# Attention with a gated side branch on one core: another order of the PSUM banks, and a closing chain in halves

### Which function is being tuned?

```python
xn = layernorm(x)
a  = layernorm(xn) * ln_g + ln_b
q, k, v = split(a @ w_qkv + b_qkv)                  # 16 heads x 8
s  = q @ k.T * hd**-0.5 + rel_bias[i - j]           # 512 x 512 for each head
att = softmax(s) @ v
y  = x + (att @ w_out + b_out) \
       + sigmoid(xr @ W_r.T) * (relu(xk @ W_k.T)**2 @ W_v.T)
# xr, xk: xn mixed with the xn of the token before
```

### What was edited?

`bank(tile)` was `tile % 3`, with tile 63 in bank 1. So tile 63 used the bank of tile 61 and tile 1 of the next batch that of tile 63, two tiles behind; the others were three or four behind. Now a ring of banks is built in which each tile takes the bank of three tiles before, but for two named tiles that take that of two before: 6 and 38 for maxima, 46 and 54 for scores. The ring closes over 64 tiles.

In the last batch the scores from tile 40 on rotate over six banks, the three of the scores and the three of the maxima. The closing chain (last copy of `av_ps`, its transposes, reciprocal and product, transposes back, copy, output product, addition, store) is done in two halves of 256 tokens, each stage in banks of its own.

```diff
-def bank(tile):
-    return 1 if tile == 4 * STEPS - 1 else tile % 3
-
-def since_bank(tile):
+def ring(early):
+    banks = [0, 1, 2]
+    for tile in range(3, 4 * STEPS):
+        banks.append(banks[-2] if tile in early else 3 - banks[-1] - banks[-2])
+    return tuple(banks)
+
+MAX_BANKS = ring((6, 38))
+SCORE_BANKS = ring((46, 54))
+
+def since(banks, tile):
     back = 1
-    while bank((tile - back) % (4 * STEPS)) != bank(tile):
+    while banks[(tile - back) % (4 * STEPS)] != banks[tile]:
         back += 1
     return back
+
+DRAIN = 4 * (STEPS - LEAD)
+DRAIN_BANKS = tuple(n for t in (3, 2, 1) for n in (SCORE_BANKS[DRAIN - t], 3 + MAX_BANKS[4 * STEPS - t]))
+
+def drain_bank(tile):
+    return DRAIN_BANKS[(tile - DRAIN) % len(DRAIN_BANKS)]
...
+        def score_ps(tile, b):
+            if isinstance(b, int) and b == B - 1 and tile >= DRAIN:
+                n = drain_bank(tile)
+                return sc_ps[:, n, :] if n < 3 else max_ps[:, n - 3, :]
+            return sc_ps[:, SCORE_BANKS[tile], :]
... (sync)
-            store(B - 1)
-            sp.wait_ge(y_stored, 16 * B)
+            for h in range(2):
+                sp.wait_ge(tail_y_ready, h + 1)
+                blocks = slice(2 * h, 2 * h + 2)
+                sp.dma_start(out[B - 1].rearrange("(j p) c -> p j c", p=P)[:, blocks], y_sb[:, blocks]).then_inc(y_stored, 16)
+            sp.wait_ge(y_stored, 16 * (B + 1))
... (tensor, max_tile_of)
-                free = n - since_bank(tile) + 1
+                free = n - since(MAX_BANKS, tile) + 1
... (tensor, score_tile_of)
-                free = n - since_bank(4 * s + i) + 1
-                if positive(free):
-                    pe.wait_ge(probs_ready, free)
+                tile = 4 * s + i
+                if not isinstance(b, int) or b < B - 1 or tile < DRAIN:
+                    free = n - since(SCORE_BANKS, tile) + 1
+                    if positive(free):
+                        pe.wait_ge(probs_ready, free)
+                elif tile >= DRAIN + len(DRAIN_BANKS):
+                    pe.wait_ge(probs_ready, n - len(DRAIN_BANKS) + 1)
+                elif drain_bank(tile) < 3:
+                    last = max(t for t in range(DRAIN) if SCORE_BANKS[t] == drain_bank(tile))
+                    pe.wait_ge(probs_ready, b * 4 * STEPS + last + 1)
+                else:
+                    last = max(t for t in range(4 * STEPS) if MAX_BANKS[t] == drain_bank(tile) - 3)
+                    pe.wait_ge(rows_maxed, b * 4 * STEPS + last + 1)
... (tensor, the end)
-            for name in ("o3", "onT", "out"):
-                use(name, B - 1)
+            halves = [slice(2 * h, 2 * h + 2) for h in range(2)]
+            for h, blocks in enumerate(halves):
+                pe.wait_ge(tail_raw_ready, h + 1)
+                for n, j in enumerate(range(TB)[blocks]):
+                    last = nc.tensor.transpose(max_ps[:, h, n * P:(n + 1) * P], o_raw[:, j * P:(j + 1) * P], idf[:, :])
+                last.then_inc(tail_made, 1)
+            pe.wait_ge(o_n_ready, 3)
+            for h, blocks in enumerate(halves):
+                pe.wait_ge(tail_n_ready, h + 1)
+                for n, j in enumerate(range(TB)[blocks]):
+                    last = nc.tensor.transpose(sc_ps[:, h, n * P:(n + 1) * P], o_n[:, j, :], idf[:, :])
+                last.then_inc(tail_onT_made, 1)
+            for h, (blocks, of) in enumerate(zip(halves, (max_ps[:, 2, :], sc_ps[:, 2, :]))):
+                pe.wait_ge(tail_oT_ready, h + 1)
+                for n, j in enumerate(range(TB)[blocks]):
+                    last = nc.tensor.matmul(of[:, n * P:(n + 1) * P], oT[:, j * P:(j + 1) * P], w_sb[:, W_O, :],
+                                            start=True, stop=True)
+                last.then_inc(tail_out_made, 1)
... (scalar: copies of o_raw and oT in two halves; vector: reciprocal, product and addition in two halves)
```

More of the change, by code:

```diff
@@ L199, in build @@
         o_made = sem("o_made")
-        onT_made = sem("onT_made")
         out_made = sem("out_made")
@@ L250, in build @@
         waited = sem("waited")
+        tail_raw_ready = sem("tail_raw_ready")
+        tail_made = sem("tail_made")
+        tail_rsum_ready = sem("tail_rsum_ready")
+        tail_n_ready = sem("tail_n_ready")
+        tail_onT_made = sem("tail_onT_made")
+        tail_oT_ready = sem("tail_oT_ready")
+        tail_out_made = sem("tail_out_made")
+        tail_y_ready = sem("tail_y_ready")
         block = ctx.enter_context(nc.Block())
@@ L475, in take_bank @@
                         done = {"xnT": xnT_ready, "xaT": xaT_ready, "v": v_staged, "r": th_ready, "kf": relu_ready,
-                                "kv": kv_read, "onT": oT_ready, "out": y_ready}[before]
+                                "kv": kv_read, "out": y_ready}[before]
                     pe.wait_ge(done, count)
@@ L533, in use @@
                                         idf[:, :]).then_inc(m_made, 1)
-                elif name == "onT":
-                    pe.wait_ge(o_n_ready, 4)
-                    transposes(o_n[:, :, :].rearrange(flat), onT_made)
                 elif name == "out":
@@ L557, in max_tile_of @@
                 part = rows_of(head, KMAX)
-                nc.tensor.matmul(max_ps[:, bank(tile), :], Q[part, head // 2, i * P:(i + 1) * P], K[part, head // 2, :],
+                nc.tensor.matmul(max_ps[:, MAX_BANKS[tile], :], Q[part, head // 2, i * P:(i + 1) * P], K[part, head // 2, :],
                                  start=True, stop=True).then_inc(max_tile, 1)
@@ L566, in score_tile_of @@
                     pe.wait_ge(m_loaded[g], 32 * (b + 1))
-                free = n - since_bank(4 * s + i) + 1
-                if positive(free):
-                    pe.wait_ge(probs_ready, free)
+                tile = 4 * s + i
[11 more added lines that the diff above has]
+                    pe.wait_ge(rows_maxed, b * 4 * STEPS + last + 1)
                 head = 4 * g + SCORE_HEADS[i]
                 part = rows_of(head, KROWS)
-                nc.tensor.matmul(sc_ps[:, bank(4 * s + i), :], K[part, head // 2, kt * P:(kt + 1) * P], Q[part, head // 2, :],
+                nc.tensor.matmul(score_ps(tile, b), K[part, head // 2, kt * P:(kt + 1) * P], Q[part, head // 2, :],
                                  start=True, stop=True).then_inc(score_tile, 1)
@@ L645, in exp_tile @@
                 act.wait_ge(score_tile, n + 1)
-                nc.scalar.activation(probs[:, (4 * s + i) % RING, :], sc_ps[:, bank(4 * s + i), :], ACT.Exp,
+                nc.scalar.activation(probs[:, (4 * s + i) % RING, :], score_ps(4 * s + i, b), ACT.Exp,
                                      scale=SCALE).then_inc(probs_ready, 1)
@@ L702, in read_out @@
                     ins, done = nc.scalar.copy(kv_sb[:, :, :], sh_tok), kv_read
[L703 to L706, removed]
                 elif name[0] == "m":
@@ L749, in _ @@
             bodies(act, body)
-            read_av(STEPS - 1, B - 1)
-            read_out("onT", B - 1)
+            act.wait_ge(av_step, B * STEPS)
+            act.wait_ge(o_made, 3)
+            token_halves = [slice(2 * P * h, 2 * P * (h + 1)) for h in range(2)]
+            for tokens in token_halves:
+                nc.scalar.copy(o_raw[:, tokens], av_ps[:, tokens]).then_inc(tail_raw_ready, 1)
+            act.wait_ge(out_made, B - 1)
+            for h, tokens in enumerate(token_halves):
+                act.wait_ge(tail_onT_made, h + 1)
+                nc.scalar.copy(oT[:, tokens], sc_ps[:, h, 0:2 * P]).then_inc(tail_oT_ready, 1)
         @block.vector
@@ L805, in reduce_tile @@
                 col = 4 * (hg // 2) + pos % 4
-                nc.vector.tensor_reduce(maxima[:, g % 2, 0, hg % 2, 0, col:col + 1].bitcast(fp32), max_ps[:, bank(tile), :], AX.X,
+                nc.vector.tensor_reduce(maxima[:, g % 2, 0, hg % 2, 0, col:col + 1].bitcast(fp32), max_ps[:, MAX_BANKS[tile], :], AX.X,
                                         ALU.max, negate=True).then_inc(rows_maxed, 1)
@@ L884, in _ @@
             bodies(dve, body)
-            read_out("o3", B - 1)
-            read_out("out", B - 1)
+            halves = [slice(2 * h, 2 * h + 2) for h in range(2)]
+            dve.wait_ge(o_n_ready, 3)
+            for h, blocks in enumerate(halves):
+                dve.wait_ge(tail_made, h + 1)
+                raw = max_ps[:, h, 0:2 * P].rearrange("p (j h w) -> p j h w", j=2, w=VW)
+                nc.vector.reciprocal(rsum[:, 1, blocks], raw[:, :, :, HD]).then_inc(tail_rsum_ready, 1)
+                dve.wait_ge(tail_rsum_ready, h + 1)
+                heads = o_n[:, blocks, :].rearrange("p j (h d) -> p j h d", d=HD)[:, :, 12:16, :]
+                nc.vector.tensor_tensor(heads, raw[:, :, :, 0:HD], rsum[:, 1, blocks][:, :, :, None].to_broadcast([P, 2, 4, HD]),
+                                        ALU.mult).then_inc(tail_n_ready, 1)
+            dve.wait_ge(res_ready, B)
+            dve.wait_ge(y_stored, 16 * (B - 1))
```

(4 more changed lines are left out.)

### What did one profiled run look like?

The page is one execution under the profiler, slowest core; times in us unless marked ns, Lnnn a source line. Parts: engine busy times, 40 slices in busy tenths (PEclk is TensorE's granted clock), DMA queues, the critical chain, the costliest instruction groups (busy, mean ns, idle before and its releaser), DMA issues.

```text
span 458.4 us, 9575 instructions
## 1 busy us (share of the span) xinstructions
PE 425.4 (93%) x2566; PEld 184.1 (40%) x2566; DVE 357.8 (78%) x688; ACT 329.7 (72%) x644; POOL 182.5 (40%) x303
## 2 busy tenths in 40 slices
PE   5578999999999999999999999999999999988984
PEld 3444433344434434443434333443444443423322
DVE  6846688888888798889888888879888888889511
ACT  2110587778878888788778888888878877877771
POOL 3536235425715453444615571545344461231000
PEclk9955599999999999999999999999999999999995
DMA  8970024113422153212611342215321261111000
GB/s 228 310 196 4 0 83 163 47 44 114 143 93 83 61 181 122 82 59 76 206 59 61 109 146 96 81 61 182 121 82 59 76 205 58 62 52 51 3 23 23
DMA packets 32508, 44.75 MB, mean 98 GB/s; under 512 B 5409, under 2 KB 12961, under 8 KB 32491
## 3 DMA queue, kind: packets, MB, share of 16 engines
q1 hardware_dynamic: 31667, 43.43, 29.5%
q10 hardware_dynamic: 824, 1.12, 0.7%
HBM read 20.12 MB, written 23.04 MB: 94 GB/s over the span
## 4 chain that ended last, share of the span: by engine, by line
PE 83%; DVE 9%; DMA 3%; issue 2%; ACT 2%; SPq 0%; ACTq 0%; DVEq 0%
PE max_ps L558 31%; PE av_ps L584 28%; PE sh_ps L489 9%; PE sc_ps L572 6%; DVE maxima L806 6%; PE sh_ps L496 5%; PE sh_ps L484 3%; PE sh_ps L532 2%; DMA scratch<-parts_k 1%; ACT probs L646 1%; DMA K<-scratch 1%; DVE stats L761 1%; DMA x_all<-x 1%; DMA o_scratch<-o_raw 1%; DVE xn_tok L795 1%
## 5 line engine op out<-in xcount | busy, mean ns | idle before, releaser
L806 DVE TENSOR_REDUCE maxima<-max_ps 128x1 f32<-128x512 f32 x512 | 322.0, 684 | 67.2 <-PE max_ps L558 66.2
L646 ACT ACTIVATE probs<-sc_ps 128x512 f32<-128x512 f32 x512 | 276.4, 604 | 63.1 <-PE sc_ps L572 60.9
L558 PE MATMUL max_ps<-K,Q 48*128 48x512 f32 x512 | 196.4, 466 | 13.5 <-DVE maxima L806 7.8
L572 PE MATMUL sc_ps<-Q,K 50*128 50x512 f32 x512 | 191.4, 454 | 1.0 <-ACT probs L646 0.9
L558 PEld LDWEIGHTS max_ps<-K,Q 48*128 48x128 f32 x512 | 85.9, 191 | 143.1 <-DVE maxima L806 122.2
L584 PE MATMUL av_ps<-probs,V 128*32 128x512 f32 x1024 | 138.1, 611 | 0.7 <-ACT probs L646 0.7
L572 PEld LDWEIGHTS sc_ps<-Q,K 50*128 50x128 f32 x512 | 84.0, 186 | 11.4 <-ACT probs L646 7.8
L939 POOL TENSOR_TENSOR V<-v_stage,row_sb 128x32 f32<-128x32 f32 x128 | 27.9, 253 | 68.8 <-PE av_ps L584 51.2
L584 PEld LDWEIGHTS av_ps<-probs,V 128*32 128x32 f32 x1024 | 20.4, 108 | 34.2 <-ACT probs L646 25.8
L893 POOL TENSOR_SCALAR res<-res_next 128x512 f32<-128x512 f32 x8 | 5.0, 621 | 51.9 <-issue 51.9
L657 ACT COPY o_raw<-av_ps 128x512 f32<-128x512 f32 x32 | 18.8, 588 | 9.3 <-PE av_ps L584 5.7
(11 more groups left out here) (81 smaller groups left out, 336.6 us busy)
## 6 DMA issues: line engine op xcount, KB each, us to landing
o_scratch<-o_raw SPq DMA_DIRECT2D x28, 256.0 KB, 2.1
Q<-scratch SPq DMA_DIRECT2D x64, 96.0 KB
K<-scratch SPq DMA_DIRECT2D x62, 96.0 KB
scratch<-parts_q SPq DMA_DIRECT2D x8, 512.0 KB, 2.7
scratch<-parts_k SPq DMA_DIRECT2D x7, 512.0 KB, 2.7
scratch<-parts_q SPq DMA_DIRECT2D x8, 256.0 KB, 2.9
out<-y_sb SPq DMA_DIRECT2D x8, 256.0 KB, 2.4
scratch<-parts_k SPq DMA_DIRECT2D x7, 256.0 KB, 3.0
```

Of the source, the lines that this page charges most:

```text
L558: nc.tensor.matmul(max_ps[:, bank(tile), :], Q[part, head // 2, i * P:(i + 1) * P], K[part, head // 2, :], start=True, stop=True).then_inc ...
L572: nc.tensor.matmul(sc_ps[:, bank(4 * s + i), :], K[part, head // 2, kt * P:(kt + 1) * P], Q[part, head // 2, :], start=True, stop=True).th ...
L646: nc.scalar.activation(probs[:, (4 * s + i) % RING, :], sc_ps[:, bank(4 * s + i), :], ACT.Exp, scale=SCALE).then_inc(probs_ready, 1)
L806: nc.vector.tensor_reduce(maxima[:, g % 2, 0, hg % 2, 0, col:col + 1].bitcast(fp32), max_ps[:, bank(tile), :], AX.X, ALU.max, negate=True) ...
```

### What were the times without the change?

| | before |
|---|---|
| median of three runs | 460.35 us |
| profiled execution, its own time | 460.65 us |
| span of its profile | 458.4 us |
| TensorE matmul busy | 425.4 us (93%) |
| VectorE busy | 357.8 us (78%) |
| ScalarE busy | 329.7 us (72%) |
| GpSimd busy | 182.5 us (40%) |
| chain that ended last: TensorE, VectorE, ScalarE | 83%, 9%, 2% |

### What happened to the run time?

Change in run time: -1.1%.

The changed kernel took 454.79 us (median of 4 runs, 453.56 to 455.38) against 459.99 us (median of 4, 457.63 to 461.05): 5.2 us less, ratio 0.989, 95% interval 0.985 to 0.994. Timed again (six executions against 17) it took 455.9 against 460.95 us, ratio 0.985 (0.979 to 0.992). The prediction was 453.2 us.

What follows compares the result with a forecast made beforehand. TensorE was taken to set the pace in the middle batches, with waits for banks and a stage-by-stage chain at the end. Gains of 2.8 us in the batches and 4.4 at the end, 7.2 of 460.35, gave 453.2 us, range 449.8 to 457.0.

Steps and rivals of the forecast that it cites:

- The two waits at each seam: Batch seams: bank waits of 0.34 us (maximum) and 0.18 us (score) go, about 0.5 us at seven seams, 3.6 us.
- The two-behind tiles next to a pass: Middle batches: these tiles follow a pass over the values of about a microsecond, so they should find their banks free.
- What the first and last batch pay: First and last batch: the pass stands behind the two-behind tile, so they may pay "a little"; 2.8 us net counted.
- The drain, the last 24 scores on six banks: End, no maxima left: six banks take most of ScalarE's 0.53 to 0.68 us idle per step over six steps.
- The closing chain: Last copy to last addition: in halves, stages overlap and fixed costs are paid twice; 7.2 us becomes 5.0, 2.2 less.
- The last pass: Last pass over the values, before the closing chain: 1.93 us at the lower clock, may stay as it is.

### Why was the prediction right in the total and wrong in its parts?

The prediction, 453.2 us, put 2.8 us of the gain in the batches and 4.4 us at the end. Measured were 454.8 us, and nearly all of the gain is at the end: from the last batch's step 10 on the profiled change takes 22.07 us instead of 27.43, 5.36 less, and about half of that, 2.7 us, is TensorE at its full clock where the profiled kernel before had fallen to the lower one. The new ring of banks by itself makes no difference that shows (459.35 against 459.86 us, ratio 1.001, 0.997 to 1.005). The new end with the old ring took 456.49 us, 3.4 less (ratio 0.994, 0.991 to 0.998).

- **The two waits at each seam: right.** Where one batch passes into the next, a wait of 0.34 us for a maximum bank and 0.18 us for a score bank were named, both at a tile that takes the bank of the tile two before it (two behind). Both are gone. Over seven seams the passes over the values gain 2.84 us, 0.41 us a batch of the 0.5 counted (3.62 us in a second profiled execution); that some would turn up at later waits was allowed for.
- **The two-behind tiles next to a pass: right for the middle batches.** There no new wait appears: the waits of matmuls for maximum banks between 99 and 399 us fall from twelve to six.
- **What the first and last batch pay: the step that failed.** The ring moves the bank that comes round after two tiles to other tiles, and what these cost in the first and the last batch was called "a little"; together with the later waits it was given 0.8 us. It is 2.4 us. There the pass stands behind the third tile of a step, so the two-behind tile comes ahead of it and waits for a reduction that is not done; at tile 38 of the last batch the wait grows from 0.30 to 0.91 us. Not counted at all was the run of 24 maxima ahead of the first batch, which has no pass: tile 6 waits 0.95 instead of 0.36 us. These give back nearly all of the 2.84 us that the seams gain: 0.5 us is left (1.3 us by the second execution).
- **The drain, the last 24 scores on six banks: half as much.** 2.2 us were counted, from ScalarE's idle time in each of six steps. It is 1.04 us. In the first three of these steps TensorE sets the pace, with two half output products of 0.71 us and a transpose between the tiles, and two of these steps go from 2.60 to 2.50 us, while the third stays at 2.84. Only two steps come down, from 2.60 to 2.18 us, and the last was at 2.18 already. The idle time was taken from steps without such fillers and multiplied by six.
- **The closing chain: more, and for another reason.** 2.2 us were counted for the halves at an unchanged clock; the chain lost 3.10 us. With six banks and the chain whole it takes 5.38 us, at the full clock, instead of 7.22, and in halves, at the full clock, 4.12: 1.84 us of clock and 1.26 us of overlap. In halves at the lower clock it takes 5.55 us, 1.7 less than whole. The last pass, which "may stay as it is", fell from 1.93 to 1.06 us, again by the clock. So 1.84 + 0.87 = 2.7 us of the traced 5.4 us are clock, which the sum left out: it put the pass and the chain at the same clock before and after.
- **The clock is a matter of executions.** TensorE ran at either 1.2 or 2.4 GHz (granted 0.50 or 1.00 in the rows), and in the profiled execution before it fell at about 446.4 us, as the last pass over the values began. The Trainium skill, "TensorE: Matmul & The Clock Gate", section "What's actually happening", says that a gate sets the clock by how busy the engine has lately been, at two levels. By that one would look for a busier engine with six banks; the trace doesn't agree, with 4.41 us busy of six where it kept the clock against 4.81 where it lost it. With extra transposes that kept it busy throughout, the clock stayed in the profile, and a mean of 0.950 or less came in 1 of 12 executions, against 16 of 41 of the kernel before. So activity seems to bear on it, but not in a way that these rows settle. A mean of 0.950 or less came in 5 of 29 executions of kernels with six banks at the end and in 23 of 55 with three; for the changed kernel itself it was 2 of 10. That the six banks keep the clock is thus suggested and not shown, and how they would do it stays open. Executions of the kernel before that kept a high mean clock (0.954 or more) have a median of 458.5 us against 454.9 us of the changed kernel: 3.6 us are left without the clock, which leaves about 1.5 of the 5.05 us of the second timing to it, an estimate from these medians. Drain, overlap and a store that is 0.35 us quicker explain 1.04 + 1.26 + 0.35 = 2.65 of the 3.6, and the ring 0.5 to 1.3, so the two agree within the spread of single executions.

The total came within 1.6 us of the forecast by luck, because errors met. By the two profiles, the ring, the drain and the overlap in the chain were worth 2.3, 1.2 and 0.9 us less than counted, and the clock and a quicker store, not counted, gave 2.7 and 0.35 back.

### What carries over to other kernels?

A bank that came round early was free here only where the work that covers it stands between its two uses, which differed between versions of the loop body; check the first and last body and the run-up, whose order differs, and price each with its own rows. Count idle time of a drain step by step and not as one step times their number, since a step with other work in it is bound elsewhere. Before a closing chain is costed, look at the granted clock in its slices: here the same chain took 7.22 us at the lower and 5.38 at the full clock, a difference of 1.84 us, against the 1.26 us that the overlap brought.

### What did the hardware show that was not expected?

One and the same kernel ran with mean granted clocks from 0.943 to 0.966, and times from 456.3 to 464.8 us. In the profiled executions two places differ: at the start the lower clock ended between about 56 and 64 us, and at the end it came back before TensorE's last matmul in some executions, behind it in others (with six banks alone at about 451.9 us, 1.4 us behind it), and in some not at all. A difference of one profile against one other holds both, so a gain of 5 us had to be told apart by stretches.
